# GpSimd makes the positive part of att for heads 0 to 5 in stage two, and accumulating DMAs add x to it

## What was changed

For heads 0 to 5 GpSimd writes max(att, 0) into z right after it has divided the next head's sums, and two accumulating DMAs per head (one per half of the rows, each issued after the one before has landed) add x to it from DRAM. The plain loads of x cover heads 6 and 7 alone. In the tail VectorE adds only exp's part for heads 0 to 5, takes head 6 in one operation over both halves of the rows for each part, and the statistics of half 1 are split after head 6 instead of after head 4. EARLY is now heads 0 to 5 (it was 0 to 4), LATE head 6 (it was 5 and 6), also for ScalarE's exp.

```diff
@@ -222,7 +222,7 @@
             scaled, acc_read = sem("scaled"), sem("acc_read")
             dens_ready, den_ready, rden_ready, att_joined = sem("dens_ready"), sem("den_ready"), sem("rden_ready"), sem("att_joined")
             att_ready, min_ready, exp_ready = sem("att_ready"), sem("min_ready"), sem("exp_ready")
-            own_loaded, early_pos, early_z = sem("own_loaded"), sem("early_pos"), sem("early_z")
+            own_loaded, relu_put, own_added, early_z = sem("own_loaded"), sem("relu_put"), sem("own_added"), sem("early_z")
             late_pos, late_z = sem("late_pos"), sem("late_z")
             var_ready, eps_added, pow_ready = sem("var_ready"), sem("eps_added"), sem("pow_ready")
             z_summed, mean_ready, squares_summed = sem("z_summed"), sem("mean_ready"), sem("squares_summed")
@@ -236,7 +236,7 @@
             AT = tuple(slice(tiles[0], tiles[-1] + 1) for tiles in ROW_HALVES)
             LAST = STEPS - RING
             hints = {}
-            EARLY, LATE = slice(0, H - 3), slice(H - 3, H - 1)
+            EARLY, LATE = slice(0, H - 2), H - 2
             ACT_Y = (ROW_HALVES[0], ROW_HALVES[1][2:])
             S1_GROUPS = -(-J // G)
             S1_AT = S1_GROUPS * G + 6
@@ -398,7 +398,8 @@
                     if first == 3 * UPH + 2:
                         sp.wait_ge(masks_used, 2 * GROUPS)
                         for j in range(J):
-                            sp.dma_start(z[:, j], x_own[j * P:(j + 1) * P, :].rearrange("p (h f) -> p h f", f=F)).then_inc(own_loaded, 16)
+                            sp.dma_start(z[:, j, LATE:H, :],
+                                         x_own[j * P:(j + 1) * P, LATE * F:H * F].rearrange("p (h f) -> p h f", f=F)).then_inc(own_loaded, 16)
                     if has_tiles(loaded_tiles(b)):
                         load_batch(b)
                 hints["sp"] = sp.mark_branch_hint_location()
@@ -438,6 +439,17 @@
                                             rden[:][:, :, None].broadcast_to([P, J, F]), ALU.mult).then_inc(att_ready, 1)
 
 
+                def add_own(h):
+
+                    pool.wait_ge(att_ready, h + 1)
+                    nc.gpsimd.tensor_scalar_max(z[:, :, h, :], att[:, :, h, :], 0.0).then_inc(relu_put, 1)
+                    pool.wait_ge(relu_put, h + 1)
+                    for half in range(2):
+                        if h or half:
+                            pool.wait_ge(own_added, 16 * (2 * h + half))
+                        nc.gpsimd.dma_start(z[:, AT[half], h, :], row_tiles(x_own)[:, AT[half], h * F:(h + 1) * F],
+                                            accum_op=ALU.add).then_inc(own_added, 16)
+
                 pool.wait_ge(s2_max_ready, 1)
                 nc.gpsimd.partition_all_reduce(c_max[:], s2_max[:], P, RMAX).then_inc(c_ready, 1)
                 pool.wait_ge(consts, 3)
@@ -446,6 +458,8 @@
                         pool.wait_ge(masks_ready, (h + 1) * GROUPS + GATHER_AT + 1)
                         take_att(h - 1)
                     divide(h)
+                    if h >= 1:
+                        add_own(h - 1)
                 take_att(H - 2)
                 hints["pool"] = pool.mark_branch_hint_location()
                 pool.wait_ge(squares_summed, J // 2)
@@ -537,13 +551,12 @@
                         act.wait_ge(masks_used, UPS * (units_of(b)[0] - 2))
                     nc.scalar.mul(batch_vp(b)[:, :, 0:F1], batch_big(b), 1.0 / LOW).then_inc(vp_high, 1)
 
-                def take_exp(half, heads):
-
-                    done = 2 * half + (heads == LATE) + 1
+                def take_exp(rows, heads, done):
+
                     act.wait_ge(att_ready, heads.stop)
-                    nc.scalar.activation(ey[:, AT[half], heads, :], att[:, AT[half], heads, :], ACT.Relu, scale=-1.0).then_inc(min_ready, 1)
+                    nc.scalar.activation(ey[:, rows, heads, :], att[:, rows, heads, :], ACT.Relu, scale=-1.0).then_inc(min_ready, 1)
                     act.wait_ge(min_ready, done)
-                    nc.scalar.activation(ey[:, AT[half], heads, :], ey[:, AT[half], heads, :], ACT.Exp, scale=-1.0).then_inc(exp_ready, 1)
+                    nc.scalar.activation(ey[:, rows, heads, :], ey[:, rows, heads, :], ACT.Exp, scale=-1.0).then_inc(exp_ready, 1)
 
                 def last_take_exp(half):
                     act.wait_ge(last_att, half + 1)
@@ -638,9 +651,9 @@
                         high_pos(batch_of((s + 3) // UPS))
                     if s + AHEAD < STEPS:
                         signs(s + AHEAD)
-                for half in range(2):
-                    take_exp(half, EARLY)
-                    take_exp(half, LATE)
+                take_exp(AT[0], EARLY, 1)
+                take_exp(slice(0, J), slice(LATE, LATE + 1), 2)
+                take_exp(AT[1], EARLY, 3)
                 last_take_exp(0)
                 first_stats()
                 hints["act"] = act.mark_branch_hint_location()
@@ -810,34 +823,32 @@
                                             psum[:, acc_bank(h, half, 1), 0:wide].rearrange("p (j c) -> p j c", j=J // 2),
                                             sums[:, h % 2, at, :], ALU.add).then_inc(acc_read, 1)
 
-                def parts_of(half, heads):
-
-                    return [(j, heads) for j in ROW_HALVES[half]] if heads == EARLY else [(AT[half], h) for h in range(heads.start, heads.stop)]
-
-                def add_pos(half, heads):
-
-                    if half == 0:
-                        dve.wait_ge(att_ready, heads.stop)
-                        dve.wait_ge(own_loaded, 16 * J)
-                    for at in parts_of(half, heads):
-                        last = nc.vector.scalar_tensor_tensor(out=z[:, at[0], at[1], :], in0=att[:, at[0], at[1], :], scalar=0.0,
-                                                              in1=z[:, at[0], at[1], :], op0=ALU.max, op1=ALU.add)
-                    last.then_inc(early_pos if heads == EARLY else late_pos, 1)
-
-                def add_exp(half, heads):
-
-                    dve.wait_ge(early_pos if heads == EARLY else late_pos, half + 1)
-                    dve.wait_ge(exp_ready, 2 * half + (heads == LATE) + 1)
-                    for at in parts_of(half, heads):
-                        last = nc.vector.scalar_tensor_tensor(out=z[:, at[0], at[1], :], in0=ey[:, at[0], at[1], :], scalar=-1.0,
-                                                              in1=z[:, at[0], at[1], :], op0=ALU.add, op1=ALU.add)
-                    last.then_inc(early_z if heads == EARLY else late_z, 1)
+                def add_early_exp(half):
+
+                    dve.wait_ge(own_added, 32 * EARLY.stop)
+                    dve.wait_ge(exp_ready, (1, 3)[half])
+                    for j in ROW_HALVES[half]:
+                        last = nc.vector.scalar_tensor_tensor(out=z[:, j, EARLY, :], in0=ey[:, j, EARLY, :], scalar=-1.0,
+                                                              in1=z[:, j, EARLY, :], op0=ALU.add, op1=ALU.add)
+                    last.then_inc(early_z, 1)
+
+                def add_late():
+
+                    dve.wait_ge(att_ready, LATE + 1)
+                    dve.wait_ge(own_loaded, 16 * J)
+                    nc.vector.scalar_tensor_tensor(out=z[:, :, LATE, :], in0=att[:, :, LATE, :], scalar=0.0,
+                                                   in1=z[:, :, LATE, :], op0=ALU.max, op1=ALU.add).then_inc(late_pos, 1)
+                    dve.wait_ge(late_pos, 1)
+                    dve.wait_ge(exp_ready, 2)
+                    nc.vector.scalar_tensor_tensor(out=z[:, :, LATE, :], in0=ey[:, :, LATE, :], scalar=-1.0,
+                                                   in1=z[:, :, LATE, :], op0=ALU.add, op1=ALU.add).then_inc(late_z, 1)
 
                 def take_stats():
 
                     dve.wait_ge(early_z, 2)
+                    dve.wait_ge(late_z, 1)
                     for j in ROW_HALVES[1]:
-                        nc.vector.bn_stats(stats[:, j, 0, :], z[:, j, EARLY, :])
+                        nc.vector.bn_stats(stats[:, j, 0, :], z[:, j, 0:H - 1, :])
 
                 def last_att_of(half):
 
@@ -873,9 +884,8 @@
 
                     at = AT[1]
                     dve.wait_ge(last_z, 2)
-                    dve.wait_ge(late_z, 2)
                     for j in ROW_HALVES[1]:
-                        nc.vector.bn_stats(stats[:, j, 1, :], z[:, j, LATE.start:H, :])
+                        nc.vector.bn_stats(stats[:, j, 1, :], z[:, j, H - 1, :])
                     dve.drain()
                     for j in ROW_HALVES[1]:
                         last = nc.vector.bn_aggr(mv[:, j, :], stats[:, j])
@@ -1017,16 +1027,11 @@
                     if s % 4 == 3 and s + 5 < STEPS and has_tiles(joined_tiles(batch_of((s + 5) // UPS))):
                         join(batch_of((s + 5) // UPS))
                 hints["dve"] = dve.mark_branch_hint_location()
-                add_pos(0, EARLY)
-                add_exp(0, EARLY)
-                add_pos(0, LATE)
-                add_exp(0, LATE)
```

(7 more changed lines are left out.)

## What the kernel has to compute

```python
h = jnp.einsum('ni,hif->hnf', x, W)             # x 6144x512, 8 heads of 64
s1 = jnp.einsum('hnf,hf->hn', h, a1)
s2 = jnp.einsum('hnf,hf->hn', h, a2)
scores = leaky_relu(s1[:, :, None] + s2[:, None, :], 0.2)
scores = jnp.where(adj[None] > 0, scores, -9e15)  # adj 6144x6144
att = softmax(scores, axis=-1)
out = jnp.einsum('hnm,hmf->hnf', att, h)          # to 6144x512
y = layernorm(x + elu(out), axis=-1)              # eps 1e-5, no weights
```

## Baseline

| | |
|---|---|
| median of 3 runs | 426.62 us (425.86 to 427.0) |
| the profiled execution | 426.67 us, span 424.9 us on its slowest core |
| spans of the cores | 421.2 to 424.9 us |
| busy: PE, DVE, ACT, POOL | 96%, 94%, 85%, 10% of the span |
| chain that ended last | PE 82% (L1132 59%, L1072 21%), DVE 5% |
| granted clock, 170 to 400 us | 1.00 |
| busy from 400 to 425 us: PE, DVE, ACT, POOL | 11.27, 19.63, 13.85, 2.10 us |

### Its profile

One profiled execution on the slowest core, in us unless ns is written; L12 is line 12 of the kernel. 1 busy time (PEld: TensorE's weight loads), 2 busy tenths in 40 slices (PEclk: granted clock), 3 DMA queues, 4 the chain that ended last, 5 costly groups with the idle time before them and its releaser, 6 DMA issues.

```text
span 424.9 us, 13446 instructions; the slowest of 8 cores (421.2 to 424.9 us)
## 1 busy us (share of the span) xinstructions
PE 405.9 (96%) x5594; PEld 330.8 (78%) x5594; DVE 400.2 (94%) x616; ACT 360.7 (85%) x588; POOL 42.7 (10%) x50
## 2 busy tenths in 40 slices
PE   7899999999999999999999999999999999999970
PEld 2345444444444499999999999999999999999960
DVE  2689999899998899999999999999999999999995
ACT  4565655687878589999999999999999999999953
POOL 1000000000000000030040031022022013006001
PEclk9999999999999999999999999999999999999996
DMA  7947999999997271301461301211221121200004
GB/s 199 288 145 206 275 308 326 287 337 329 320 317 285 79 180 31 89 7 22 90 140 38 86 5 29 67 24 27 36 56 28 38 55 27 54 2 4 2 2 153
DMA packets 48017, 53.04 MB, mean 125 GB/s; under 512 B 33184, under 2 KB 33232, under 8 KB 47952
## 3 DMA queue, kind: packets, MB, share of 16 engines
q1 hardware_dynamic: 47952, 52.14, 42.6%
HBM read 44.14 MB, written 7.99 MB: 123 GB/s over the span
## 4 chain that ended last, share of the span: by engine, by line
PE 82%; DVE 5%; issue 1%; POOL 0%; DVEq 0%
PE psum L1132 59%; PE psum L1072 21%; PE psum L1057 1%; DVE vn L823 1%; DVE vn L832 1%; PE psum L1059 1%; DVE ring L657 0%; DVE vn L692 0%; DVE big L686 0%; DVE stats L840 0%; DVE work L809 0%; DVE near L662 0%; DVE pos L725 0%; DVE work L805 0%; DVE near L894 0%
## 5 line engine op out<-in xcount | busy, mean ns | idle before, releaser
L1132 PE MATMUL psum<-ring,pos 128*128 128x130 f16 x2304 | 162.9, 219 | 0.1
L1132 PE MATMUL psum<-vn,neg 128*128 128x130 f16 x2304 | 161.8, 220 | 0.0
L1132 PEld LDWEIGHTS psum<-ring,pos 128*128 128x128 fp8e4 x2304 | 139.4, 97 | 0.7 <-issue 0.7
L1132 PEld LDWEIGHTS psum<-vn,neg 128*128 128x128 fp8e4 x2304 | 138.2, 98 | 0.0
L527 ACT ACTIVATE sign<-s_b,s2p 128x768 int8<-128x768 f32 x156 | 135.1, 918 | 0.0
L1072 PE MATMUL psum<-w_hl,ring 128*128 128x512 f16 x564 | 128.9, 379 | 3.1 <-DVE ring L657 1.6
L527 ACT ACTIVATE w_hl<-s_b,s2p 128x768 int8<-128x768 f32 x140 | 118.1, 919 | 0.0
L1072 PEld LDWEIGHTS psum<-w_hl,ring 128*128 128x128 f16 x564 | 51.6, 97 | 61.1 <-ACT ring L474 3.6
L474 ACT ACTIVATE ring<-vn 128x512 f16<-128x512 f32 x48 | 29.8, 623 | 21.7 <-PE psum L1072 10.6
L725 DVE SCALAR_TENSOR_TENSOR pos<-sign,near 128x768 uint32<-128x768 uint32 x50 | 47.7, 954 | 0.0
L738 DVE TENSOR_SCALAR neg<-pos 128x1536 uint32<-128x1536 uint32 x46 | 44.8, 974 | 0.2
(11 more groups left out here) (106 smaller groups left out, 255.0 us busy)
## 6 DMA issues: line engine op xcount, KB each, us to landing
vn<-in_x_c SPq DMA_DIRECT2D x24, 512.0 KB, 7.7
work<-in_adj_t SPq DMA_DIRECT2D x20, 384.0 KB, 7.7
adj_more<-in_adj_t SPq DMA_DIRECT2D x18, 384.0 KB, 7.9
weighed_rows<-big SPq DMA_DIRECT2D x24, 260.0 KB, 7.4
big<-weighed_rows SPq DMA_DIRECT2D x16, 260.0 KB, 5.4
s_b<-in_adj_t SPq DMA_DIRECT2D x10, 384.0 KB, 7.8
s_b<-s_rows SPq DMA_DIRECT2D x8, 384.0 KB, 4.3
big<-weighed_rows SPq DMA_DIRECT2D x16, 130.0 KB, 2.7
```

The lines of the kernel that those rows point to most:

```text
L1132: last = nc.tensor.matmul(acc_of(h, j, side), mask[:, s % RING, t, j * P:(j + 1) * P].bitcast(f8), values, start=first and j == rows[0], s ...
```

## On the chip

New time over old: 1.0027, so close to no change.

The changed kernel takes 428.06 us (median of 22 runs, 426.74 to 429.79), the kernel before 426.65 us in as many runs beside it. The ratio is 1.0027, with a 95% interval of 1.0018 to 1.0037: slower by 0.8 to 1.6 us. Executions in which the cores of one die ran at a lower granted clock, such as one of 449.71 us with 0.92 on cores 6 and 7, enter no ratio. The profiled execution of the changed kernel took 427.86 us, with a span of 426.1 us on its slowest core, core 5.

The account below looks back on a forecast made before the run. TensorE was taken to bound stage two, where the change gives it nothing, and VectorE the tail. Tail savings less what is given back summed to about 2.0 us off the end, for 424.7 us, range 423.6 to 427.0 us.

Parts of the forecast that it names:

- the tail is VectorE's: Tail: VectorE, still adding parts of z, gathers TensorE's last product 2.5 us after its end at 411.1 us.
- The second gather: Tail: VectorE's gather of TensorE's last product was to start at about 411.3 us, 2.3 us earlier.
- The sum of 2.0 us: Tail: z whole 1.85 us earlier, shorter second statistics, and 0.2 us back for ScalarE's last y: about 2.0 us gained.
- The first statistics: Tail, VectorE: were to grow from 1.27 us to about 1.65 us.
- the second: Tail, VectorE's second statistics: on one head instead of three, from 0.88 us to about 0.5 us.
- The additions to z: Tail, VectorE: positive part taken out saves 3.8 us; operations on six heads and one on head 6 return about 0.8 us.
- the statistics of half 0: Tail, ScalarE: were to end at 414.7 us, about 0.4 us sooner, with the last exp only after them.
- z was whole: Tail: z was to be complete about 1.85 us earlier, after ScalarE's last exp.
- off the end: Kernel end: the tail's sum of about 2.0 us was to come off it.
- the ring of masks: Stage two: was to swallow the delay of VectorE by GpSimd's six maxima, under a microsecond each.
- head 5's work on GpSimd: Before the tail, from 387.3 us: one maximum and two DMAs, about 8 us of the 14 us until 402.2 us.
- The way to the slow side that I named: Accumulating DMAs take 9 us instead of 4, x for head 5 lands at 406 us; kernel 429 us; slower overall: 0.15.

## Looking back

### Why the prediction was wrong

**What bounds the tail.** I said the tail is VectorE's, which still adds parts of z while TensorE has ended. That was right for the arithmetic. The second gather started 2.54 us after TensorE's end before and 0.41 us after it in the changed kernel.

**The sum of 2.0 us.** For the arithmetic it came out close, though not term by term. The first statistics took 1.67 us (1.65 expected) and the second 0.48 us (0.5). The additions to z for heads 0 to 6 took VectorE 7.4 us before and 3.9 us after on the slowest cores, so they fell by 3.5 us and not by 3.0. ScalarE ended the statistics of half 0 only 0.12 us sooner against TensorE's end (3.62 and 3.50 us after it) and not 0.4 us, so z was whole 1.54 us sooner and not 1.85. The last y was written 1.74 us sooner (9.75 and 8.01 us after TensorE's end), and the flag 1.95 us (10.41 and 8.46 us), in the mean of the cores. The step that failed is the one from there to "off the end". I let the end follow the last y and left the six stores of y out of the sum. They are 1.57 MB, 48 packets of 2 KB on each of 16 rings at 84 ns, so no less than 4.03 us from the first store on. The first store waits for ScalarE's statistics of half 0, and it moved by only 0.5 us against TensorE's end, from 7.25 to 6.73 us after it. Before, the stores were two bursts of three with a pause of about 0.7 us, in which the rings waited for y of half 1. The faster tail filled the pause and then had little left to shorten: 95% of the packets were done 4.91 us after the first store began before, and 4.25 us after it in the changed kernel.

**The main cause of the outcome** is this: the tail's 1.9 us are lost in the stores, and GpSimd's maxima add 1.25 us to stage two. With the new tail alone, without any work on GpSimd, the kernel was 0.14% slower than before (0.03 to 0.25%), though its arithmetic was 1.9 us shorter. With three of the six stores left out in both, the new tail was 1.8 us faster than the old one. In the cores' mean 1.86 us of the gain reach the end with half the stores, and 0.35 us with all. Of these 1.5 us, 0.9 us is the new tail ending sooner with fewer stores, and 0.6 us the old tail ending later with them, which stays unexplained. The two costs don't simply add: 0.6 us for the tail and 1.25 us for stage two would be 1.85 us, and the whole change lost 0.8 to 1.6 us.

**Where the rest of the tail's gain goes.** With the new tail alone the last y comes 1.70 us sooner after TensorE's end than before, 95% of the store packets 1.14 us, the last packet 0.56 us and the end 0.35 us, in the mean of the cores. So 0.6 us goes into the steady rate of the stores, another 0.6 us into the last ring, and 0.2 us behind the last packet. The last ring is late where an instruction fetch falls among the stores. When the copy of the flag was held back until all stores had landed, so that one fetch alone came near them, the burst took 4.79 us on a core whose fetch took 0.31 us and 5.53 us where it took 1.12 us. The kernel before has that fetch too, 1.6 to 1.9 us after its first store, and its stores took 5.08 to 5.16 us from first to last packet where it took 0.31 to 0.38 us, and 5.32 to 5.67 us where it took 0.58 to 1.13 us. So the fetch is no new cost. What is new is that no pause follows it: the last packet came 0.38 us after 95% of them before, 0.96 us with the new tail alone, and still 0.91 us with the flag held back. That a late ring catches up in the pause is my reading of this; the trace doesn't name the ring of a packet. The flag is also copied 2 us earlier against TensorE's end, so the four fetches that follow it, the first of them after 2.1 to 3.0 us, meet the last stores: on the changed kernel's slowest core two began at 422.5 us, when 95% of the store packets were done by 422.85 us, and the last store packet ended at 425.1 us. The trace shows this meeting, but holding the flag back shortened the burst by only 0.07 us in the mean, so what it costs the slowest core stays open. So does why the slowest core loses time with the new tail alone, where the mean of the cores gains 0.35 us. The Trainium skill says, in DMA: Bandwidth & Descriptors, section "Queues, rings and completion order", that each DMA engine takes turns between the queue rows that have work for it, a packet at a time; a burst that ends late by about the time of a fetch agrees with it.

**Stage two.** I said that VectorE waits for TensorE there and that the ring of masks would swallow what GpSimd's maxima cost VectorE. Neither held. In the kernel before VectorE is as full as TensorE, busy for 99.89 of the 100 us from 200 to 300 us:

```profile
core 1: us, PE busy (x) PEld busy (x) DVE busy (x) ACT busy (x) POOL busy (x), PEclk, DMA share, GB/s
200.00:300.00 100.00, 100.00 (x1762) 100.00 (x1759) 99.89 (x130) 100.00 (x120) 16.72 (x15) 1.00 0.25 54
```

A maximum takes 1.73 us, not the 0.8 us I had put, and lengthens the neg masks that run beside it from 0.95 to 1.25 us. That VectorE has no lead over TensorE at that place is seen from TensorE's stall there, of 0.21 to 0.30 us; head 0's maximum lengthens the neg masks as much, and there TensorE stalls on two of the eight cores alone (0.21 and 0.15 us). Five such stalls and smaller ones make stage two 1.25 us longer in the mean (262.38 to 263.63 us). With the maxima and no DMAs the stalls stood at the same places; with neither, stage two took 262.33 us; with the DMAs and no maxima those of heads 0 to 4 were gone. The Trainium skill's page SBUF — State Buffer, section "SBUF: two separate sides", says that VectorE and GpSimd share a port pair as an exclusive lock: a VectorE operation in a two-port mode, or one with two SBUF inputs against a GpSimd operation that reads SBUF, and one of GpSimd exclude each other, and the one that starts second waits for the whole of the other. The trace agrees that such operations hold each other up, but the neg masks, which started 0.12 us after a maximum of 1.73 us, lost 0.30 us and not all of it.

**The DMAs.** I gave head 5's work on GpSimd 8 us out of the 14 us (14.9 by the times I took) before the tail. On the slowest core the maximum started at 387.92 us, the second DMA was issued at 395.61 us and its last packet ended at 398.8 us: 10.9 us, of which the two DMAs took 4.5 and 3.2 us from issue to last packet. That is well ahead of the tail's start at 403.01 us. The way to the slow side that I named, late x, did not happen.

### What to carry to other kernels

When a tail's arithmetic is shortened, add up the stores behind it as well: the first store's start plus the packets per ring times the time of one is a floor, and a pause between two bursts of stores is about all that a faster last tile can win. To test it, leave out the stores that come first in both kernels and see whether the gain shows, and look at how the old kernel's own end moves by it. An engine that is busy almost without a gap and feeds another through a ring may have no lead at the very place where work is put beside it; look at when its results are awaited there, not at the depth of the ring.

### What the runs showed of the hardware

- The length of a burst of stores goes with that of a single 8 KB instruction fetch in its middle, with all later fetches held back: 4.79 to 4.80 us where it took 0.31 us, 5.34 to 5.53 us where it took 0.90 to 1.12 us. The longer fetch is in each pair of neighbouring cores that of the core whose TensorE ended later in its own span; whether the neighbour's stores are the reason wasn't tried.
- What the same work of GpSimd costs TensorE changes when it moves by a few us. Head 6's att started at 387.05 us in the kernel before, with a stall of TensorE of 0.2 to 0.3 us on two cores and none on six. It cost 0.74 us when it came at 388.2 us, and 0.09 us at 396.4 us; together with the issue of a DMA at 388.7 us it came to a stall of 1.4 to 1.8 us.
- Two neighbouring cores (0 and 1, 2 and 3, and so on) end apart. In the mean of the runs the earlier and the later of a pair ended at 421.63 and 422.65 us before, and at 421.01 and 423.04 us with the new tail alone. So the new tail made the earlier core 0.6 us faster and the later one 0.4 us slower, and only the later one counts.
